# Graph kernel, edge passes: no small copies on VectorE, gathers indexed straight from the edge list, and in the per-channel softmax pass the relu on ScalarE and the difference to the maximum on TensorE

### What does this kernel compute?

```python
# L2 (the pass called e2, kind "soft")
m = jax.nn.relu(node_feats[src] + edge_feats) + EPS          # 50000 x 128, EPS = 1e-07
seg_max = jax.ops.segment_max(m, dst, num_segments=n)
ex = jnp.exp(m - seg_max[dst])
denom = jax.ops.segment_sum(ex, dst, num_segments=n)
agg = jax.ops.segment_sum(m * ex / denom[dst], dst, num_segments=n)
msg = agg / jnp.maximum(jnp.linalg.norm(agg, axis=-1, keepdims=True), 1e-12)
feats = node_feats + msg * jnp.linalg.norm(node_feats, axis=-1, keepdims=True)
out = feats @ mlp_w + mlp_b
# L0 (e0, "sum"): plain segment sum of node rows, then a GRU
# L1 (e1, "attn"): softmax attention over 8 heads, keys and values from edges too
# L3 (e3 and e4, "gat"): two GAT convolutions with 2 heads, leaky relu scores
```

### What was edited?

- All passes: the index copies on VectorE are gone, and the GpSimd gathers take their indices from the edge list in SBUF; their loop over groups is unrolled (constants instead of registers).
- All softmax passes: the running maximum lies in one strip of four groups with one column ahead of it, so the copy of the last maximum to the head is made for one group in four.
- e1, e3, e4: the multiply of values by weights of the group before moves between the scan of the maximum and the difference that reads it (for e1 behind the difference).
- e2: the relu moves from VectorE to ScalarE, without the 1e-7 (which is added per node later), into a ring of four; the difference is two TensorE matmuls (identity times maximum, minus identity times message) into PSUM banks 2 and 3, read by ScalarE; product and sums on VectorE run two groups behind; gathered rows are turned two groups ahead; turning back and storing run three behind.

```diff
@@ edges_gpsimd
-            def body(x):
-                g, s = x.g, x.s
-                if past(g, RING):
-                    pool.wait_ge(SEM[e, "expanded"], g - RING + 1)
-                pool.wait_ge(SEM[e, "idx_here"], g + 1)
-                pool.sem_inc(gate_pool, 1)
+            for x in map(Group, range(GROUPS)):
+                if past(x.g, RING):
+                    pool.wait_ge(SEM[e, "expanded"], x.g - RING + 1)
                 for j in range(CH):
+                    c = x.g * CH + j
                     pool.indirect_dma_start(rows_in[:, x.r, j, 0:k], None, table_d[e], bass.IndirectOffsetOnAxis(
-                        ap=idx[:, x.r, j:j + 1], axis=0)).then_inc(SEM[e, "rows_here", x.r], 16)
-            stream(pool, body)
+                        ap=src[:, c:c + 1], axis=0)).then_inc(SEM[e, "rows_here", x.r], 16)
@@ edges_tensor
+            def difference(x):
+                g, s = x.g, x.s
+                pe.wait_ge(SEM[e, "u"], g + 1)
+                if x.r == 0:
+                    pe.wait_ge(SEM[e, "u_head"], x.v + 1)
+                if past(g, 2):
+                    pe.wait_ge(SEM[e, "clipped"], 2 * (g - 1))
+                pe.matmul(bank(X_BANK + s), w("ident"), U_EX[x.r], start=True, stop=False)
+                pe.matmul(bank(X_BANK + s), minus_ident[:, :], message[x.r], start=False, stop=True).then_inc(
+                    SEM[e, "x"], 1)
...
-                if kind in ("sum", "soft") and more:
+                if kind == "sum" and more:
                     sources(x.by(1))
-                if kind != "sum" and past(g, 2):
+                if kind == "soft" and below(g, GROUPS - 2):
+                    sources(x.by(2))
+                if kind == "soft":
+                    difference(x)
+                if kind == "soft" and past(g, 3):
+                    turn_back(x.by(-3))
+                if kind in ("attn", "gat") and past(g, 2):
                     turn_back(x.by(-2))
@@ edges_vector
-            def copy_idx(x):
...
-                nc.vector.tensor_copy(idx[:, x.r, :], src[:, bass.ds(g * CH, CH)]).then_inc(SEM[e, "idx_here"], 1)
...
-            def messages(x):
...
-                nc.vector.tensor_scalar(score[:, s, :], bank(V_BANK + s), 0.0, 1e-7, ALU.max, ALU.add).then_inc(
-                    SEM[e, "scored"], 1)
...
-                if past(g, 1):
-                    nc.vector.tensor_copy(U[:, s, 0:1], U[:, 1 - s, GE:GE + 1]).then_inc(SEM[e, "u_head"], 1)
...
+                if x.r == 0:
+                    head = U[:, 0:1]
+                    if past(g, 1):
+                        nc.vector.tensor_copy(head, U_END[RING - 1]).then_inc(SEM[e, "u_head"], 1)
...
+                init = U_END[(x.r - 1) % RING] if past(g, 1) else LOW
+                nc.vector.tensor_tensor_scan(U_IN[x.r], a, flag_b[:, x.r, :], init, ALU.max, ALU.add).then_inc(
+                    SEM[e, "u"], 1)
...
                 running_max(x)
                 if kind == "attn" and below(g, GROUPS - 1):
                     product(x.by(1))
+                if kind == "soft":
+                    if past(g, 2):
+                        weighted(x.by(-2))
+                        scans(x.by(-2))
+                    return
+                if past(g, 1) and (kind == "gat" or not below(g, GROUPS - 1)):
+                    weighted(x.by(-1))
+                differences(x)
+                if kind == "attn" and below(g, GROUPS - 1) and past(g, 1):
+                    weighted(x.by(-1))
                 if past(g, 1):
-                    softmax_sums(x.by(-1))
+                    scans(x.by(-1))
@@ edges_scalar
+            def messages(x):
+                g, s = x.g, x.s
+                act.wait_ge(SEM[e, "expanded"], g + 1)
+                if past(g, RING):
+                    act.wait_ge(SEM[e, "u"], g - RING + 1)
+                    act.wait_ge(SEM[e, "x"], g - RING + 1)
+                    act.wait_ge(SEM[e, "pv"], g - RING + 1)
+                nc.scalar.activation(message[x.r], bank(V_BANK + s), ACT.Relu).then_inc(SEM[e, "scored"], 1)
...
-                    nc.scalar.activation(clip[:, n, :], xd[:, s, :], ACT.Relu, scale=sign).then_inc(
+                    nc.scalar.activation(clip[:, n, :], bank(X_BANK + s) if kind == "soft" else xd[:, s, :], ACT.Relu,
+                                         scale=sign).then_inc(
                         SEM[e, "clipped"], 1)
...
+                if kind == "soft" and below(g, GROUPS - 1):
+                    messages(x.by(1))
                 if kind != "sum":
                     weights(x)
...
+                if kind == "soft" and past(g, 3):
+                    store(x.by(-3))
@@ after e2
-                nc.vector.scalar_tensor_tensor(R[:, tiles, 0:D], R[:, tiles, 0:D], -1.0, live_rows(tiles, D),
-                                               ALU.mult, ALU.mult).then_inc(part_done[b], 1)
+                nc.vector.scalar_tensor_tensor(R[:, tiles, 0:D], R[:, tiles, 0:D], 1e-7,
+                                               live_rows(tiles, D, minus_live), ALU.subtract, ALU.mult).then_inc(
+                    part_done[b], 1)
```

More of the change, by code:

```diff
@@ L124 @@
         ("s.lo", 1), ("s.hi", 1), ("s.lof", 1), ("s.hif", 1), ("e0.edges", 0),
-        ("s.deg_out", 1), ("s.live", 1),
+        ("s.deg_out", 1), ("s.live", 1), ("s.minus", 1),
         ("s.within", 2), ("s.total", 2), ("s.total_out", 1), ("s.run", 1), ("s.end", 1), ("s.end2", 1), ("s.end3", 1),
@@ L128 @@
         ("s.slot", 1), ("s.slot2", 1), ("s.slot3", 1),
-        ("mean", 1), ("mean2", 1), ("gb", 1), ("a.wb", 4),
+        ("mean", 1), ("mean2", 1), ("gb", 1), ("a.wb", 4), ("minus_i", 1),
         ("g.att", 4), ("g.comp", 1), ("g.comp_out", 1),
@@ L226, in gnn @@
         live = sb("live", [P, TILES])
+        minus_live = sb("minus_live", [P, TILES])
+        minus_ident = sb("minus_ident", [P, P])
         slot = sb("slot", [P, TILES], U32)
@@ L251, in gnn @@
         rows_in = sb("rows_in", [P, RING, CH, MAXROW])
-        idx = sb("idx", [P, RING, CH], U32)
         marks_b = sb("marks_b", [P, RING, 2 * GE], BF16)
@@ L262, in gnn @@
         score = sb("score", [P, 2, GE])
-        U = sb("U", [P, 2, GE + 1])
+        message = [score[:, 0, :], score[:, 1, :], one_hot[:, 0, :], one_hot[:, 1, :]]
+        U = sb("U", [P, 1 + RING * GE])
+        U_IN = [U[:, 1 + r * GE:1 + (r + 1) * GE] for r in range(RING)]
+        U_EX = [U[:, r * GE:(r + 1) * GE] for r in range(RING)]
+        U_END = [U[:, (r + 1) * GE:(r + 1) * GE + 1] for r in range(RING)]
         xd = sb("xd", [P, 2, GE])
@@ L279, in bank @@
             return PS[:, b * BANK:b * BANK + n]
-        V_BANK, Q_BANK, A_BANK = 0, 3, 4
+        V_BANK, Q_BANK, A_BANK, X_BANK = 0, 3, 4, 2
         K_BANKS = {"attn": (2, 7), "gat": (2, 2)}
@@ L297, in gnn @@
         TABLES = len(PARTS) * 16
-        gate_pool = sem("gate_pool")
         gate_sp = sem("gate_sp")
@@ L312, in gnn @@
             kind = KINDS[e]["kind"]
-            for n in ["idx_here", "expanded", "num", "turned", "evac"] + USED[kind]:
+            for n in ["expanded", "num", "turned", "evac"] + USED[kind]:
                 SEM[e, n] = sem(f"{e}_{n}")
@@ L380, in gnn @@
         z = [sb(f"z{k}", [P, TILES]) for k in range(8)]
-        We_f = sb("We_f", [K_ATTR, 2 * D])
-        We_hi, We_mid, We_lo = (sb(f"We_{n}", [K_ATTR, 2 * D], BF16) for n in BIAS_PART)
+        We_f = score[0:K_ATTR, 0, 0:2 * D]
+        We_hi, We_mid, We_lo = (xd[0:K_ATTR, 0, n * D:(n + 1) * D].bitcast(BF16) for n in range(3))
         We_kv = sb("We_kv", [K_ATTR, 2 * D], BF16)
@@ L460, in edges_gpsimd @@
             k = KINDS[e]["row"]
-            def body(x):
-                g, s = x.g, x.s
-                if past(g, RING):
-                    pool.wait_ge(SEM[e, "expanded"], g - RING + 1)
-                pool.wait_ge(SEM[e, "idx_here"], g + 1)
-                pool.sem_inc(gate_pool, 1)
+            if e == "e0":
+                pool.wait_ge(loaded["src"], LOADS["src"])
+            for x in map(Group, range(GROUPS)):
+                if past(x.g, RING):
+                    pool.wait_ge(SEM[e, "expanded"], x.g - RING + 1)
                 for j in range(CH):
+                    c = x.g * CH + j
                     pool.indirect_dma_start(rows_in[:, x.r, j, 0:k], None, table_d[e], bass.IndirectOffsetOnAxis(
-                        ap=idx[:, x.r, j:j + 1], axis=0)).then_inc(SEM[e, "rows_here", x.r], 16)
-            stream(pool, body)
+                        ap=src[:, c:c + 1], axis=0)).then_inc(SEM[e, "rows_here", x.r], 16)
         def linear(pe, name, terms_):
@@ L650, in turn_max @@
                     pe.wait_ge(SEM[e, "max_evac"], g)
-                transposes(MAX_BANK, [U[:, s, 0:GE], score[:, s, :]]).then_inc(SEM[e, "max_turned"], 1)
+                transposes(MAX_BANK, [U_EX[x.r], score[:, s, :]]).then_inc(SEM[e, "max_turned"], 1)
             if kind == "attn":
@@ L664, in edges_tensor @@
                 sources(Group(0))
+                if kind == "soft":
```

(73 more changed lines are left out.)

### What does the profiler show before the change?

One profiled execution on the slowest core, in us unless ns is written; L12 is line 12 of the kernel. 1 busy time (PEld: TensorE's weight loads), 2 busy tenths in 40 slices (PEclk: granted clock), 3 DMA queues, 4 the chain that ended last, 5 costly groups with the idle time before them and its releaser, 6 DMA issues. The chain is left out here.

```text
span 3740.4 us, 64268 instructions
## 1 busy us (share of the span) xinstructions
PE 2341.4 (63%) x14265; PEld 1908.3 (51%) x14265; DVE 2785.0 (74%) x4350; ACT 1624.6 (43%) x3227; POOL 2392.1 (64%) x2164
## 2 busy tenths in 40 slices
PE   2443336699999956665555464666666346666663
PEld 2333324566666633555555354666665346666653
DVE  4444444389999954699999646999999369999993
ACT  1111103255555533455555423555555135555551
POOL 6777751467777750577777517777775377777752
PEclk9999998689999978777777767999999679999996
DMA  7555550367878740476667507887776268788861
GB/s 240 127 128 127 126 111 12 115 188 225 226 214 225 218 121 1 135 200 194 195 198 200 154 28 198 207 208 210 208 206 182 61 186 209 209 206 209 209 173 42
DMA packets 668323, 620.13 MB, mean 166 GB/s; under 512 B 75730, under 2 KB 574994, under 8 KB 667738
## 3 DMA queue, kind: packets, MB, share of 16 engines
q1 hardware_dynamic: 312986, 225.80, 24.5%
q0 software_dynamic: 88336, 220.66, 21.5%
q10 hardware_dynamic: 266928, 172.84, 15.0%
HBM read 436.19 MB, written 183.01 MB: 166 GB/s over the span
## 5 line engine op out<-in xcount | busy, mean ns | idle before, releaser
L469 POOL DMA_INDIRECT rows_in<-e_table,idx x1568 | 1809.3, 1154 | 760.5 <-issue 516.9
L1008 ACT ACTIVATE clip<-xd 128x512 f32<-128x512 f32 x784 | 486.2, 620 | 209.9 <-DVE xd L906 208.3
L1031 ACT ACTIVATE rows_out<-PS 128x512 f32<-128x512 f32 x490 | 290.6, 593 | 626.3 <-PE PS L640 605.3
L925 DVE TENSOR_TENSOR_SCAN den<-rw,den,pw 128x512 f32<-128x512 f32 x388 | 496.5, 1280 | 3.2 <-PE PS L640 3.2
L600 PE MATMUL PS<-W,rows_in 128*128 128x128 f32 x784 | 241.8, 308 | 406.8 <-DVE one_hot L851 216.3
L925 DVE TENSOR_TENSOR_SCAN num<-rw,num,pv 128x512 f32<-128x512 f32 x388 | 489.1, 1261 | 0.0
L469 POOL DMA_INDIRECT rows_in<-in_x,idx x392 | 391.0, 997 | 132.5 <-issue 113.1
L640 PE MATMUL PS<-W,num 128*128 128x128 f32 x1960 | 372.9, 323 | 34.0 <-ACT rows_out L1031 16.3
L900 DVE TENSOR_TENSOR_SCAN U<-score,U,marks_b 128x512 f32<-128x512 f32 x291 | 371.9, 1278 | 0.0
L995 ACT ACTIVATE qx<-PS 128x512 f32<-128x512 f32 x196 | 117.7, 600 | 562.0 <-PE PS L601 547.4
L600 PEld LDWEIGHTS PS<-W,rows_in 128*128 128x128 f32 x784 | 120.7, 154 | 452.2 <-DVE one_hot L851 319.5
(11 more groups left out here) (244 smaller groups left out, 4749.0 us busy)
## 6 DMA issues: line engine op xcount, KB each, us to landing
marks_b<-marks_d SPq DMA_DIRECT2D x294, 256.0 KB
win<-e_window SPq DMA_DIRECT2D x1176, 64.0 KB
e_out<-rows_out ACTq DMA_DIRECT2D x196, 268.0 KB
e_out<-rows_out ACTq DMA_DIRECT2D x98, 512.0 KB
e_out<-rows_out ACTq DMA_DIRECT2D x98, 272.0 KB
e_out<-rows_out ACTq DMA_DIRECT2D x98, 256.0 KB, 2.6
rows_in<-e_table,idx POOLq DMA_INDIRECT x1568
A<-in_ea SPq DMA_DIRECT2D x98, 256.0 KB, 4.8
```

Of the source, the lines that this page charges most:

```text
L469: pool.indirect_dma_start(rows_in[:, x.r, j, 0:k], None, table_d[e], bass.IndirectOffsetOnAxis(ap=idx[:, x.r, j:j + 1], axis=0)).then_inc( ...
L925: nc.vector.tensor_tensor_scan(out[:, s, :], rw[:, s, :], x, init, ALU.mult, ALU.add).then_inc(SEM[e, n], 1)
L1008: nc.scalar.activation(clip[:, n, :], xd[:, s, :], ACT.Relu, scale=sign).then_inc(SEM[e, "clipped"], 1)
L1031: nc.scalar.activation(rows_out[:, s, :, 0:D], bank(b).rearrange("p (c d) -> p c d", d=D), ACT.Copy).then_inc(SEM[e, "evac"], 1)
```

### How fast was the old version?

| | us |
|---|---|
| median of 3 runs | 3753.02 (3750.42 to 3754.91) |
| profiled execution, span | 3740.4 |

### What did the forecast say?

Edge passes hold most of the span, each with its own bound (GpSimd, VectorE or TensorE). Gains of 40 + 60 + 8 + 6 = 114 us, shaded to 110, gave 3643 us, between 3595 and 3695; faster 0.94.

### Faster or slower?

Run time went down by 2.8%.

The changed kernel took 3642.73 us (median of 4 runs, 3636.39 to 3651.81) against 3751.72 us for the kernel before in the same comparison (4 runs, 3743.44 to 3754.91): a ratio of 0.9717, 95% interval 0.9698 to 0.9736. It is faster by 2.8%, close to the 3643 us that were forecast. The terms of the sum did not hold nearly as well as their sum.

The account below looks back on a forecast made before the run.

Parts of the forecast that it names:

- e1: Edge pass where TensorE is never idle: a gain of 8 us at most.
- e3, e4: Edge pass bound by VectorE, 6.3 us a group: about 0.3 us a group saved, 30 us in the pass.
- e2: Edge pass, GpSimd bounds once VectorE falls to about 4.5 us: 5.3 to 5.6 us a group, about 40 us gained.
- e0: Pass bound by 392 gathers of 1.25 us: an earlier start gives some 6 us.
- the 0.20 us wait between maximum and difference: e3 and e4, VectorE: this wait goes, one part of the about 0.3 us a group saved.
- The forecast floor: e3 and e4: passes fall down to GpSimd's own time, (336.3 + 89.7) / 71 = 6.0 us a group.
- TensorE is never idle: e1: TensorE already has no idle time, so the pass gains 8 us at most.
- the price of a gather: e2: gathers average 1.19 us against a 0.95 median elsewhere because those overlapping VectorE's difference or product run long.
- the longer pipeline: Whole kernel: the summed gain of 114 us is shaded to 110 for it.
- TensorE in e2: e2: two added matmuls, 2.3 to 2.7 us a group, make about 5 us, fitting if the clock rises with load.
- The forecast way to a slower kernel: e2: TensorE's clock stays at 0.76, 5 us become 6.5, e2 loses 55 us; near 3770 us, slower 0.03.

### Why the total came out right and its terms did not

The main cause of the gain is VectorE's order in the two GAT passes e3 and e4: the multiply of the group before now stands between the scan of the maximum and the difference that reads it. With everything changed but this order they took 618.9 and 617.5 us, with it 597.5 and 596.9. That is 42.0 of the 110.0 us by which the five passes got shorter (the profiled span fell by 106). By pass, e3 and e4 gave 35.8 and 38.4 us (a group took 6.305 us before, 5.926 and 5.923 after), e1 26.6, e0 6.0, and e2, with the relu on ScalarE and the difference on TensorE, 3.2 us.

**e3 and e4: right in mechanism, too small.** The prediction said that VectorE bounds them and that the index copy, three of four head copies and the 0.20 us wait between maximum and difference would give 30 us each. With only the index copies taken out (and the gathers' loop unrolled with them), the passes fell by 4.5 and 6.9 us. The order is worth 21.4 and 20.6 us, the largest single item. The strip of maxima, with its head copy for one group in four, accounts for the rest, from 628.8 to 618.9 and from 628.4 to 617.5 us, or 0.10 and 0.11 us a group. By VectorE's start times in e3 (2300 to 2750 us, means) 0.05 us of that lies before the scan, where the head copy was, and 0.06 us between the scan and the difference that reads it (1.49 us, then 1.43), which no term of the forecast had; why that wait got shorter stays open. The forecast floor, 6.0 us a group for GpSimd, was no floor: with only the index copies gone a gather in e3 took 982 ns instead of 1176, because it met VectorE's instructions at other moments (28 of 321 gathers ran over 1.05 us there, 121 of 285 before). In the end VectorE (549.29 of 560 us) and GpSimd (busy time and issue gaps 500.4 of 500, with no wait for any engine) are both full, and which of the two sets the 5.926 us was not separated.

**e1: 8 us at most were forecast, 26.6 measured.** The step that failed is "TensorE is never idle". It was busy 551.28 of 560 us (750 to 1310) at a granted clock of 0.97, and the gathers waited 39.2 us for the index copies queued on VectorE, as this row of the kernel before in e1 (750 to 1310 us) shows:

```profile
L469 POOL DMA_INDIRECT rows_in<-e_table,idx x350 | 400.6, 1145 | 165.4 <-issue 125.3 <-DVE idx L830 39.2 <-PE PS L579 0.9
```

The idle time alone would be near the 8 us; what the forecast left out is the clock. Three times in this pass, at 795, 1078 and 1242 us, the granted clock fell to 0.50 (1.2 GHz) for 6.8 us, each time behind a few us in which TensorE was in part idle. The second of them (columns: PE, PEld, DVE, ACT and POOL busy us, then clock, DMA share, GB/s):

```profile
1070.00:1078.00 8.00, 6.19 (x35) 3.94 (x34) 6.86 (x12) 5.33 (x10) 5.98 (x7) 1.00 0.85 229
1078.00:1085.00 7.00, 7.00 (x29) 4.81 (x27) 5.61 (x8) 1.18 (x4) 3.79 (x4) 0.52 0.65 182
```

With the index copies alone removed, TensorE was busy 530.00 of 530 us (750 to 1280), the clock stayed at 1.00 from 760 to 1327 us, and the pass fell by 19.9 us. An estimate from these numbers: TensorE was idle 26.5 us of the whole pass before and 19.0 us after, 7.5 us less, and three times 6.8 us at half the clock cost about 10 us, which makes 18 of the 19.9 us. That the waits for the copies also brought on the three falls of the clock was not tested by itself; no other trace has them between 770 and 1320 us. The strip of maxima brought 5.5 us more (631.8 to 626.3) and the order on VectorE 1.2. TensorE's own load keeps all kernels without index copies at 6.047 to 6.114 us a group.

**e2: 40 us were forecast, 3.2 measured.** That GpSimd bounds e2 once VectorE is relieved was right: with two gathers a group instead of four a group took 4.703 us instead of 5.791. The step that failed is the price of a gather. The prediction blamed the difference and the product on VectorE for the long gathers (1191 ns against 0.95 us) and expected 5.3 to 5.6 us a group with the difference gone; it was 5.791. The mean fell to 1151 ns only. With the relu and the difference left on VectorE it was 1159 ns, and with the product left out as well it was still 1092 ns, with nothing but scans on VectorE. In the kernel before, 63 of the 127 long gathers of a stretch began under the product, 64 under the scan of the maximum and none under the difference; in the changed kernel 8 of 140 began under the product and 132 under a scan. So the product did hold gathers up, but no gather of that stretch met the difference, and in the changed kernel it was again scans that gathers met, and the scans all stayed. The second part, the longer pipeline, was shaded at 4 us and cost 10.9: the time from the last gather to the last sum grew from 16.1 to 27.0 us (to 22.2 in another trace with the same e2), and took back most of the 14.1 us by which the gathers themselves ended earlier (579.5 to 565.4 us from first to last). With e2's rebuild put back and all else kept, e2 took 584.3 us instead of 592.4 (590.4 in that other trace). The time of that kernel was 3624.32 us, a ratio of 0.9687 (0.9671 to 0.9703), whose interval touches that of the full change, 0.9717 (0.9698 to 0.9736). So the rebuild brought nothing and, by its pass, cost 6 to 8 us. What e2 gained came from the rest of the change: 0.8 us with the index copies gone (594.8 us) and 10.5 us with the strip of maxima (584.3 us).

The Trainium skill, page "SBUF — State Buffer", section "SBUF: two separate sides", says that VectorE and GpSimd arbitrate for one port pair, that a VectorE instruction with two inputs in SBUF contends for it only with a GpSimd instruction that reads SBUF, and that whichever of the two starts first has the pair for its whole instruction while the other blocks. By that rule, the traces agree for gathers behind a scan (a gather reads its indices from SBUF): the long ones end a fixed 0.75 us after the end of such a scan, and in e1 of the changed kernel (800 to 1250 us) none of the 61 gathers that began under the scan of the maximum, whose score comes from PSUM, ran long, while 52 of 75 under the numerator scan did. The other direction isn't seen, and the measurement decides: in e2 of the changed kernel (1560 to 2040 us) 79 of 83 denominator scans began while a gather was already running, and none of these took longer than 1.29 us.

Which gathers are hit is a matter of when they start, as two of e3 of the changed kernel show:

```profile
2499.80 1.28 DVE L945 TENSOR_TENSOR_SCAN num<-rw,num,pv 128x512 f32<-128x512 f32 x1
2499.82 0.95 POOL L473 DMA_INDIRECT rows_in<-e_table,src  x1 [0.30 <-issue]
...
2502.09 1.29 DVE L912 TENSOR_TENSOR_SCAN U<-score,U,marks_b 128x512 f32<-128x512 f32 x1
2502.58 1.55 POOL L473 DMA_INDIRECT rows_in<-e_table,src  x1 [0.30 <-issue]
```

Over e1 to e4 of all seven traces, every gather that began when a scan with both streams in SBUF had 0.30 to 1.20 us left ran long (over 1.05 us; about 2,700 gathers). Of the about 3,250 that began when it had less than 0.29 us or more than 1.21 us of its 1.28 left, one did.

**TensorE in e2: right.** Two matmuls of 1.2 to 1.3 us each came on top (four records of about 0.6 us a group), the granted clock from 1500 to 2010 us rose from 0.76 to 0.94 with TensorE busy 376.79 us there instead of 296.27, and it fits (179.13 of 240 us from 1800 to 2040). The forecast way to a slower kernel, a clock that stays at 0.76, didn't come about.

**e0: right**, 6.0 us.

The total was met by luck, because the errors cancel: 37 us too much for e2 (of which 4 had been taken off for the pipeline), 14 too little for e3 and e4, 19 too little for e1.

### What carries over to other kernels?

Before work is moved off a full engine, add up the second engine's busy time and its issue gaps in the same stretch: if they fill it too, the gain is what that engine's own instructions get shorter by, and this has to be measured per partner instruction, not read off one overlap. A small copy that gates another engine's loads costs what the engine that bounds the pass loses by it, not its own length: 98 copies of 0.16 us cost 19.9 us in e1, where TensorE waited and its clock fell, and 4.5 us in e3. An independent instruction put between a producer and its reader on one engine is worth the whole wait (here 0.21 us in each of 196 groups). A deeper pipeline has to be paid at the end of each pass (here 6 to 11 us for one group more).

### What did the runs show of the hardware?

- A gather on GpSimd takes 0.95 us undisturbed. When it begins under a VectorE scan of 1.28 us with both streams in SBUF that has 0.30 to 1.20 us left, it ends 0.75 to 0.77 us after the scan's end, so it takes up to 1.95 us; under the product (both inputs in SBUF, 0.69 us) and under the one-hot comparison (0.46 us; 84 of the 166 long gathers in e3 of the changed kernel, 2300 to 2800 us) it ends 0.81 to 0.84 us after their end. Begun in a scan's first 0.06 us or its last 0.29 us, it is not held up.
- So the mean gather depends on the phase of the two engines: in e3 it was 1176 ns before, 982 with the index copies gone and 1180 with everything changed, for the same gathers.
- In e1 a group takes 6.05 to 6.06 us in the changed kernel, with e2 put back and with VectorE's old order, so the pass sits on TensorE's limit with VectorE 96% busy beside it (507.70 of 530 us).
- In the kernel with e2 put back TensorE's granted clock was 0.50 (1.2 GHz) from 200 to 500 us, in e0 (which none of the edits to e2 touches), where it was 1.00 before and in the changed kernel, with TensorE busy 122 of 300 us in one and 121 in the other; e0's last gather started at 516.5 us instead of 516.9. This pass, bound by gathers, did not feel TensorE's clock.
